# A GRU step with one PSUM bank for each of r, z and n: new product order, fewer seeds, and z h made in two operations of 32 columns

## The diff under test

Each of r, z and n gets a PSUM bank of its own in each of two buffers, one ScalarE copy seeds all three, and it is placed behind the tanh. The products of the state are made as r, n, z, each with 64 columns. The sigmoid of r is written into the tile of the inputs, and the scan now multiplies by the PSUM tile and adds the tile of the inputs. VectorE waits once for r and n's product together, and once for each half of the addends. z h is made in two operations of 32 columns. The output projection is made in two matmuls of 128 stationary columns for four steps, into one bank. At the start, the biases come as one row on one partition, the initial state is loaded by another queue behind the first x weights, the zeroing of the banks is done in whole matmuls, and four more matmuls on zeros are added.

```diff
-        ps_rh = [pb(f"ps_rh{i}", 2 * BW * 2) for i in range(2)]
-        ps_z = [pb(f"ps_z{i}", BW) for i in range(2)]
-        ps_in = pb("ps_in", GATES * BW)
-        ps_y = [pb(f"ps_y{i}", D) for i in range(2)]
-        ps_once = pb("ps_once", 2 * GATES * BW)
+        ps_all = [pb(f"ps_gates{i}", GATES).rearrange("p (g w) -> p g w", g=GATES) for i in range(2)]
+        ps_gates = [g[:, :, 0:2 * BW] for g in ps_all]
+        ps_sums = [g[:, :, 1::2] for g in ps_gates]
+        ps_r, ps_z, ps_n = ([g[:, k, :] for g in ps_sums] for k in range(GATES))
+        ps_biases = ps_all[BIAS_BANK[0]][:, BIAS_BANK[1], 2 * BW:]
+        ps_in = pb("ps_in")[:, 0:GATES * BW]
+        ps_y = pb("ps_y")[:, 0:D]
...
             load_x(0, 0)
             sp.dma_start(wi[:, 0].rearrange("p j n -> p (j n)"), w_ih[:, 0, :]).then_inc(s_wi[0], 16)
+            sp.dma_start(h_init[:, :], h0).then_inc(s_h0, 16)
...
-            sp.wait_ge(s_wi[1], 16)
+            sp.wait_ge(s_wi[0], 16)
             sp.dma_start(wt[:, :, :], w_out).then_inc(s_wo, 16)
...
-            act.dma_start(bias_rows[::B, :], gate_biases.rearrange("j a n -> j (a n)")).then_inc(s_bias, 16)
-            act.dma_start(h_init[:, :], h0).then_inc(s_h0, 16)
+            act.dma_start(bias_row[:, :], gate_biases.rearrange("j a n -> a (j n)")).then_inc(s_bias, 16)
             act.dma_start(wi[:, 1].rearrange("p j n -> p (j n)"), w_ih[:, 1, :]).then_inc(s_wi[1], 16)
...
-                if seeds:
-                    act.wait_ge(s_inputs, t + 2)
-                    if not known_below(t, 1):
-                        act.wait_ge(s_u, t)
-                    seed_z(s + 1)
-                    seed_r(s + 1)
-                act.wait_ge(s_rh, t + 1)
-                act.activation(r[:, :, 1], ps_rh[s % 2][:, 2 * BW::2], ACT.Sigmoid).then_inc(s_r, 1)
-                if seeds:
-                    seed_n(s + 1)
+            def seed(s):
+                act.activation(ps_sums[s % 2], inputs[:, s % 2, 1:, :, 1], ACT.Copy).then_inc(s_seed, 1)
...
+            def step(t, s, rounds):
+                act.wait_ge(s_rp, t + 1)
+                act.activation(inputs[:, s % 2, 0, :, 0], ps_r[s % 2], ACT.Sigmoid).then_inc(s_rn, 1)
                 act.wait_ge(s_zp, t + 1)
                 act.activation(factors[:, :, 1], ps_z[s % 2], ACT.Sigmoid, scale=-1.0).then_inc(s_u, 1)
                 for c in range(HALVES):
                     act.wait_ge(s_npre, HALVES * t + c + 1)
                     act.activation(addends[:, c * HW:(c + 1) * HW, 0], n_pre[:, c * HW:(c + 1) * HW, 1],
-                                   ACT.Tanh).then_inc(s_n, 1)
+                                   ACT.Tanh).then_inc(s_addends[c], 1)
+                if not peeled(t, T - 1):
+                    act.wait_ge(s_inputs, t + 2)
+                    if not known_below(t, 1):
+                        act.wait_ge(s_u, t)
+                    seed(s + 1)
...
+                if peeled(t, FLAG_STEP + 1):
+                    act.wait_ge(s_obias, 16)
+                    act.wait_ge(s_flags, 7)
+                    seed_y()
+                elif s % GROUP == 2 and not known_below(t, GROUP):
+                    act.wait_ge(s_y, 2 * rounds + s // GROUP)
+                    seed_y()
...
             def hidden_product(t, s):
+                old = hT_init[:, :, :] if known_below(t, 1) else hT[:, :, (s - 1) % RING, :]
                 for c in range(HALVES):
                     pe.wait_ge(s_hT, HALVES * t + c + 1)
                     if known_below(t, 1):
                         pe.wait_ge(s_wh[c], 16)
                     if c == 0:
-                        pe.wait_ge(s_seedrh, t + 1)
-                    done = tiles(ps_rh[s % 2][:, ::2], hT[:, c, s % RING, :], wh[:, c], 0, 2 * BW)
-                done.then_inc(s_rh, 1)
+                        pe.wait_ge(s_seed, t + 1)
+                    done = tiles(ps_r[s % 2], old[:, c], wh[:, c], BW, 2 * BW)
+                done.then_inc(s_rp, 1)
+                for c in range(HALVES):
+                    done = tiles(ps_n[s % 2], old[:, c], wh[:, c], 0, BW)
+                done.then_inc(s_rn, 1)
                 if known_below(t, 1):
                     pe.wait_ge(s_wz, 16)
-                pe.wait_ge(s_seedz, t + 1)
                 for c in range(HALVES):
-                    done = tiles(ps_z[s % 2], hT[:, c, s % RING, :], wh_z[:, c], 0, BW)
+                    done = tiles(ps_z[s % 2], old[:, c], wh_z[:, c], 0, BW)
                 done.then_inc(s_zp, 1)
...
+            def project(slot, c):
+                return pe.matmul(ps_y, hT[:, c, slot * GROUP:(slot + 1) * GROUP, :].rearrange("p t b -> p (t b)"),
+                                 wt[:, c, :], start=False, stop=True, skip_group_check=True)
...
             def set_flags(bank, start=True):
...
-                for j in range(BLOCKS):
-                    done = pe.matmul(bank[j * B:(j + 1) * B, :], zeros[:, 0:B], zeros[:, 0:bank.shape[1]],
-                                     start=start, stop=True, tile_position=(0, j * B), skip_group_check=True)
-                done.then_inc(s_flags, 1)
+                pe.matmul(bank, zeros[:, 0:P], zeros[:, 0:bank.shape[1]],
+                          start=start, stop=True, skip_group_check=True).then_inc(s_flags, 1)
...
             def spread_biases():
                 for j in range(BLOCKS):
-                    done = pe.matmul(ps_once[j * B:(j + 1) * B, :], ones[j * B:j * B + 1, 0:B],
-                                     bias_rows[j * B:j * B + 1, :], start=True, stop=True,
-                                     tile_position=(j * B, j * B), skip_group_check=True)
+                    done = pe.matmul(ps_biases[j * B:(j + 1) * B, :], ones[0:1, 0:B],
+                                     bias_row[0:1, j * BIASES:(j + 1) * BIASES], start=True, stop=True,
+                                     tile_position=(0, j * B), skip_group_check=True)
                 done.then_inc(s_biasp, 1)
+            def keep_warm():
+                pe.matmul(ps_y, zeros[:, 0:P], zeros[:, :], start=True, stop=True, skip_group_check=True)
             pe.wait_ge(s_const, 1)
-            for bank in ps_z + ps_rh + ps_y[0:1]:
-                set_flags(bank)
+            for i, gates in enumerate(ps_gates):
+                for k in range(GATES):
+                    if (i, k) != BIAS_BANK:
+                        set_flags(gates[:, k, :])
+            keep_warm()
             pe.wait_ge(s_const, 2)
             pe.wait_ge(s_bias, 16)
             spread_biases()
+            for _ in range(WARM):
+                keep_warm()
             input_product(0, 0, 0)
             pe.wait_ge(s_spread, 1)
+            set_flags(ps_gates[BIAS_BANK[0]][:, BIAS_BANK[1], :])
             input_product(1, 1, 0)
             for t in range(RING):
...
             def step(t, s, rounds):
...
-                dve.wait_ge(s_r, t + 1)
+                dve.wait_ge(s_rn, 2 * (t + 1))
                 for c, half in enumerate(halves):
-                    dve.tensor_tensor_scan(*(a[:, half, :].rearrange("p e k -> p (e k)") for a in (n_pre, r)),
-                                           ps_rh[s % 2][:, c * BW:(c + 1) * BW], 0.0, ALU.mult, ALU.add).then_inc(s_npre, 1)
+                    dve.tensor_tensor_scan(n_pre[:, half, :].rearrange("p e k -> p (e k)"),
+                                           ps_gates[s % 2][:, GATES - 1, c * BW:(c + 1) * BW],
+                                           inputs[:, s % 2, 0, half, :].rearrange("p e k -> p (e k)"),
+                                           0.0, ALU.mult, ALU.add).then_inc(s_npre, 1)
                 dve.wait_ge(s_u, t + 1)
-                dve.scalar_tensor_tensor(addends[:, :, 1], factors[:, :, 1], 1.0,
-                                         h_init[:, :] if known_below(t, 1) else states[:, :, 1],
-                                         ALU.subtract, ALU.mult, reverse0=True).then_inc(s_kept, 1)
                 for c, half in enumerate(halves):
-                    dve.wait_ge(s_n, HALVES * t + c + 1)
-                    if c == 0:
-                        dve.wait_ge(s_kept, t + 1)
+                    dve.scalar_tensor_tensor(addends[:, half, 1], factors[:, half, 1], 1.0,
+                                             h_init[:, half] if known_below(t, 1) else states[:, half, 1],
+                                             ALU.subtract, ALU.mult, reverse0=True).then_inc(s_addends[c], 1)
+                for c, half in enumerate(halves):
+                    dve.wait_ge(s_addends[c], 2 * (t + 1))
                     pairs = [a[:, half, :].rearrange("p e k -> p (e k)") for a in (states, factors, addends)]
                     dve.tensor_tensor_scan(*pairs, 0.0, ALU.mult, ALU.add).then_inc(s_h, 1)
                 for c, half in enumerate(halves):
                     dve.wait_ge(s_h, HALVES * t + c + 1)
-                    dve.transpose(hT[:, c, (s + 1) % RING, :], states[:, half, 1]).then_inc(s_hT, 1)
```

(139 more changed lines are left out.)

## The program it belongs to

```python
def cell(h, x):
    gi = x @ W_ih + b_ih
    gh = h @ W_hh + b_hh
    i_r, i_z, i_n = jnp.split(gi, 3, axis=-1)
    h_r, h_z, h_n = jnp.split(gh, 3, axis=-1)
    r = jax.nn.sigmoid(i_r + h_r)
    z = jax.nn.sigmoid(i_z + h_z)
    n = jnp.tanh(i_n + r * h_n)
    h_new = (1.0 - z) * n + z * h
    return (h_new, h_new)
...
    scale = jnp.mean(jnp.abs(weight))
    w_t = jnp.clip(jnp.round(weight / (scale + EPS)), -1.0, 1.0)
    w_ste = weight + jax.lax.stop_gradient(w_t * scale - weight)
    return jnp.einsum('bsi,oi->bso', x, w_ste) + bias
...
    x = x + ffn(scan_of_cell(cond_2048, x), weight, bias)
```

## Where the time went without the edit

| | before |
|---|---|
| median of 3 runs | 89.48 us (89.29 to 89.54) |
| profiled execution: its own time | 89.63 us |
| its span in the trace | 87.6 us |
| TensorE, matmuls busy | 63.7 us (73%) |
| VectorE busy | 58.8 us (67%) |
| ScalarE busy | 45.9 us (52%) |
| granted TensorE clock, mean | 1.0 |
| chain that ended last, by engine | DVE 55%, ACT 17%, issue 11%, PE 6%, DMA 5% |

### One profiled run, no edit

The page is one execution under the profiler, slowest core; times in us unless marked ns, Lnnn a source line. Parts: engine busy times, 40 slices in busy tenths (PEclk is TensorE's granted clock), DMA queues, the critical chain, the costliest instruction groups (busy, mean ns, idle before and its releaser), DMA issues.

```text
span 87.6 us, 4682 instructions
## 1 busy us (share of the span) xinstructions
PE 63.7 (73%) x1866; PEld 46.0 (52%) x1866; DVE 58.8 (67%) x288; ACT 45.9 (52%) x236; POOL 0.2 (0%) x4
## 2 busy tenths in 40 slices
PE   4998978766677777777766777777677777777540
PEld 3314766444555555666645555555566666664520
DVE  2025469989877686668566877777666866786770
ACT  0231685564556655755356555655575555655410
POOL 0000000000000000000000000000000000000000
PEclk9999999999999999999999999999999999999999
DMA  1997502200140022200310023001300120002112
GB/s 32 229 402 225 138 18 56 71 4 11 35 114 8 0 64 64 67 0 6 125 60 0 0 86 94 0 0 60 120 0 7 54 73 4 7 0 73 54 60 60
DMA packets 4995, 5.43 MB, mean 62 GB/s; under 512 B 1040, under 2 KB 4212, under 8 KB 4980
## 3 DMA queue, kind: packets, MB, share of 16 engines
q1 hardware_dynamic: 4396, 4.26, 16.6%
q10 hardware_dynamic: 584, 0.96, 2.9%
HBM read 4.17 MB, written 1.05 MB: 60 GB/s over the span
## 4 chain that ended last, share of the span: by engine, by line
DVE 55%; ACT 17%; issue 11%; PE 6%; DMA 5%; ACTq 2%; DVEq 1%
DVE n_pre L435 15%; DVE states L447 15%; DVE inputs L417 12%; ACT ps_z L231 6%; DVE addends L439 6%; ACT r L261 6%; DMA wi<-w_ih 5%; ACT ps_rh L234 4%; DVE hT L450 3%; PE ps_rh L293 3%; PE ps_once L293 2%; ACTq L220 1%; DVE w_delta L476 1%; PE ps_in L293 1%; DVE wt L479 1%
## 5 line engine op out<-in xcount | busy, mean ns | idle before, releaser
L293 PE MATMUL ps_rh<-wh,hT 128*32 128x128 f32 x512 | 21.0, 283 | 18.9 <-DVE hT L450 18.9
L293 PE MATMUL ps_in<-wi,x_in 128*32 128x192 f32 x496 | 26.8, 333 | 0.3 <-DMA wi<-w_ih 0.3
L293 PEld LDWEIGHTS ps_rh<-wh,hT 128*32 128x32 f32 x512 | 12.3, 109 | 27.9 <-DVE hT L450 25.6
L435 DVE TENSOR_TENSOR_SCAN n_pre<-r,ps_rh 128x64 f32<-128x64 f32 x64 | 14.9, 274 | 15.4 <-ACT r L261 15.4
L231 ACT ACTIVATE ps_z<-inputs 128x64 f32<-128x64 f32 x32 | 7.5, 235 | 27.9 <-DVE inputs L417 27.9
L447 DVE TENSOR_TENSOR_SCAN states<-factors,addends 128x64 f32<-128x64 f32 x64 | 15.2, 279 | 3.3
L293 PEld LDWEIGHTS ps_in<-wi,x_in 128*32 128x32 f32 x496 | 13.8, 111 | 4.3 <-issue 1.2
L268 ACT ACTIVATE addends<-n_pre 128x32 f32<-128x32 f32 x64 | 13.1, 234 | 1.8 <-DVE n_pre L435 0.3
L293 PE MATMUL ps_z<-wh_z,hT 128*32 128x64 f32 x512 | 13.0, 219 | 0.0
L330 PE MATMUL ps_y<-wt,hT 128*32 128x128 f32 x248 | 12.2, 273 | 0.0
L293 PEld LDWEIGHTS ps_z<-wh_z,hT 128*32 128x32 f32 x512 | 11.3, 111 | 0.0
(11 more groups left out here) (42 smaller groups left out, 23.1 us busy)
## 6 DMA issues: line engine op xcount, KB each, us to landing
x_in<-xT SPq DMA_DIRECT2D x8, 128.0 KB, 2.5
x_res<-x_rows SPq DMA_DIRECT2D x8, 128.0 KB, 2.1
y_rows<-y SPq DMA_DIRECT2D x7, 128.0 KB
wi<-w_ih SPq DMA_DIRECT2D x1, 384.0 KB, 3.9
wi<-w_ih ACTq DMA_DIRECT2D x1, 384.0 KB, 4.6
wh<-w_hh SPq DMA_DIRECT2D x1, 256.0 KB, 4.1
wh<-w_hh ACTq DMA_DIRECT2D x1, 256.0 KB, 4.8
wh_z<-w_hz ACTq DMA_DIRECT2D x1, 256.0 KB, 4.9
```

What stands on the lines that cost most here:

```text
L293: done = pe.matmul(bank[j * B:(j + 1) * B, :], stationary, w[:, j, c0:c1], start=start, stop=stop, tile_position=(0, j * B), skip_group_ch ...
L435: dve.tensor_tensor_scan(*(a[:, half, :].rearrange("p e k -> p (e k)") for a in (n_pre, r)), ps_rh[s % 2][:, c * BW:(c + 1) * BW], 0.0, AL ...
```

## Forecast, written ahead of the run

A step was taken as bounded by a loop through all engines, the new part ending in z's product. 27 steps x 0.06 = 1.6 us plus 1.6 us at the start gave 3.2 us saved: 86.3 us, between 83.5 and 88.2.

## Measured

Faster: a run takes 6.0% less time than it did.

The changed kernel takes 84.2 us against 89.46 us, a ratio of 0.940 (0.936 to 0.944). The traced execution took 83.77 us with a span of 81.9 us, where before it was 87.6. Six of ten executions were some 1.6 to 2.9 us longer than 84.2 us and are left out of the ratio; in the one of them that was traced, TensorE came to its faster rate only past 10 us, and not by 5.4.

What follows compares the result with a forecast made beforehand.

Steps and rivals of the forecast that it cites:

- the four steps that prepare weights: Steps with weight preparation: no gain expected, so the step gain counted only 27 times.
- the split of z h: First half of 32 columns releases the state's scan some 0.05 us earlier than the 0.30 us of 64 columns.
- z's product sets when z h starts: z's product, behind 32 weight loads instead of 16, ends the step's new path; z h starts at 1.38 us.
- the time at which z's product is done: In each step, z's product starts at 0.56 us instead of 0.36 and ends at 1.08 after the first state product.
- r's early product and the seeds' removal: In each step, seeds off the path and r split from n bring r, n and its scans some 0.15 us earlier.
- The start: x's weights, issued at 2.28 and landed at 6.90, issued one place earlier, with one seed instead of three: 1.6 us saved.
- The way to a slower time: 64-column loads as slow as 128: z 0.16 us later still, step 0.10 us longer, 90.6 us; slower given 0.08.
- The read-outs: Output read-outs in the steps hide under the wait for z; no cost counted.

Runs made afterwards that it cites:

- the changed kernel again: The changed kernel run once more, unchanged, on the same chip as the run without the added matmuls: 83.56 us in one run, 85.8 to 87.1 in five.

## Looking back

### Why the time fell, and where the prediction was off

The kernel went from 89.46 to 84.2 us because a step of its recurrence fell from 2.32 to 2.11 us, 31 times. In the step traced, r's product comes first and the seeds (ScalarE's copies of the next step's inputs into PSUM) are out of its way, so the sigmoid of r started 0.53 us behind the first product in place of 0.76, and z h, the product of z and the old state, at 1.25 in place of 1.39. That is 0.14 of the 0.21 us. The other 0.07 lie between z h, now made in two operations, and the scan that makes the new state. 31 times 0.21 would be 6.5 us and 5.05 came: the four steps that prepare weights gained less, and two steps took 2.67 and 2.80 us, where the longest two before, besides the preparing ones, took 2.69 and 2.45.

The prediction, 86.3 us between 83.5 and 88.2, had the direction, and it had right what limits z h after the change. But it put z h at 1.38 us, hardly earlier than the 1.39 of before, and so left the whole gain of a step, 0.06 us, to the split of z h: 1.6 us over the steps, a third of what came. Its gain at the start, 1.6 us, was too large by 0.95. These two errors go opposite ways: with the 0.65 us that the start gained the sum would have been 87.2 us, so it is in part luck that 86.3 lies no further off. What a PSUM bank for each of r, z and n and the projection in two larger matmuls are worth by themselves was not tried.

- **z's product sets when z h starts.** The prediction said that what is new in the step ends in z's product, which now stands third. That held: with half of z's matmuls left out z h started 0.07 us earlier, and the step fell from 2.11 to 2.02 us. It is ahead by these 0.07 us only: z h then started right behind the scans that make n's argument.
- **The term that was mis-sized is the time at which z's product is done.** The prediction took 0.28 us for 16 weight loads with 64 columns, read between the first load of z's group and that of the next in the trace before, so z, behind 32 of them, would start at 0.56 us and, 0.52 later, be done at 1.08. Here 32 loads took 0.45 us (59.19 - 58.74) and z's own 16 took 0.22; it was done at 0.91. The row of before followed a group of 128 columns that was still running: z's first matmul came 0.11 us after its load there and 0.05 here. That this is why the 0.28 was too long was argued from these rows and not tried. So u, the sigmoid of -z, came 0.14 us earlier than predicted and z h 0.13, and the step gained 0.21 us instead of 0.06. Over the steps that is most of the difference between the predicted 1.6 us and the measured 5.05.
- **r's early product and the seeds' removal need each other.** r's sigmoid started at 0.53 us instead of 0.76. With n's product made ahead of r's it was back at 0.75 us, z h at 1.41 and the step at 2.24; with the three seeds back around r it was at 0.77 in the loop, z h at 1.40, and the step at 2.22 to 2.23. There, undoing either one undoes the earlier start of r, so these gains don't add up. Behind the loop the seeds cost less: r's sigmoid at 0.68 us, the step at 2.15.
- **z h in two operations** was predicted to release the state's scan 0.05 us earlier. With one operation of 64 columns the scan started 0.33 us behind z h, with two 0.23, and the step was 0.10 us longer: 1.4 to 1.7 us in the whole. So the split gained 0.07 us against the kernel before, and 0.10 against the changed kernel without it.
- **The four steps that prepare weights** were predicted to gain nothing. They went from 2.30, 2.35, 2.61 and 2.40 us to 2.18, 2.25, 2.31 and 2.31, 0.61 us together.
- **The start** was predicted to gain 1.6 us from an earlier load of x's weights and from fewer seeds. It gained 0.65: the weights were no longer waited for (issued at 1.32 us, landed about 4.7 later), but TensorE, with the zeroing of the banks, the biases and the added matmuls on zeros, was busy until 7.0 us. The prediction left that work out of the sum. It isn't simply in the way: without the four added matmuls the first product started 0.8 us earlier, but the input's 16 then took 1.51 us in place of 0.86, and the first state scan came at 11.62 us, 1.35 later than in the trace with them in which TensorE's rate rose by 5.4 us. Nor does it always pay: in another trace of the changed kernel those 16 took 1.51 us too, and the first state scan came at 12.95 us. In runs side by side the kernel took 84.25 to 85.42 us without them, and with them 83.56 once and 85.77 to 87.05 five times.
- **The way to a slower time**, 64 columns taking as long per load as 128, did not happen: 14 ns a load (0.45 us for 32) against 22 (0.36 for 16). The read-outs did hide: the step from 56.65 to 58.74 has one and took 2.09 us.

### What to carry to other kernels

In a recurrence, count each engine's work from the start of the step and look at what each operation is released by; copies that only prepare the next step belong behind the last operation that the loop waits for, and the product whose result is used first belongs first. Two moves of this kind can each be worthless alone, since the operation starts at the later of the two. A duration between two groups of matmuls in a trace can hold what the group before had left to do, so it should not be carried over to another order unchecked. Work on zeros that is to raise TensorE's rate takes its time in every run; judge it by the whole spread of the times, not by the shortest.

### What the runs showed of the hardware

The same six instructions on zeros, behind the same work, took 1.56 us in one trace of the changed kernel and 2.93 in another, and the input's next 16 took 0.86 and 1.51. First the trace after, then the changed kernel again:

```profile
5.44 1.56 PE L374 MATMUL ps_y<-zeros 128*128 128x256 f32 x6
...
6.93 0.86 PE L283 MATMUL ps_in<-wi,x_in 128*32 128x192 f32 x16
```

```profile
5.91 2.93 PE L374 MATMUL ps_y<-zeros 128*128 128x256 f32 x6
...
8.77 1.51 PE L283 MATMUL ps_in<-wi,x_in 128*32 128x192 f32 x16
```

The column of the granted clock shows 1.00 in both (the rows below give a window, its length, TensorE's busy time and instructions, the granted clock, the DMA's share and GB/s; first the trace after, then the changed kernel again), so it does not tell the two apart; the count of instructions in the window does.

```profile
5.00:7.00 2.00, 2.00 (x18) 1.00 1.03 380
```

```profile
5.00:7.00 2.00, 2.00 (x11) 1.00 1.04 380
```

The durations stand at about two to one, as 1.2 and 2.4 GHz would have it. The Trainium skill, page "TensorE: Matmul & The Clock Gate", Part 1, says that TensorE starts at 1.2 GHz, that activity releases it to 2.4, and that the point varies from run to run. The traces agree that it varies: what ran ahead was the same in both, busy from 1.19 us on, and the rate rose by 5.4 us in one and past 10 us in the other. They don't agree on how far: that section puts the scatter at 500 ns either way, and here it is over 4 us. The 2.6 us between their spans (81.9 and 84.5) is as much as the order of r's and n's products was worth (2.4 to 2.7 us).

TensorE also waited where the profile shows nothing that it waited for ("issue"), at the same two steps in both traces of the changed kernel (2.67 and 2.80 us in place of 2.10). With the edits above, other steps grew and by other amounts: the largest was 2.46 without the matmuls on zeros and 3.58 with half of z. Their cause was not tried.
